# Stored low parts of the input projection's weights, and where the output weights' low parts are made

**Profile.** The page is one execution under the profiler, slowest core; times in us unless marked ns, Lnnn a source line. Parts: engine busy times, 40 slices in busy tenths (PEclk is TensorE's granted clock), DMA queues, the critical chain, the costliest instruction groups (busy, mean ns, idle before and its releaser), DMA issues.

```text
span 549.4 us, 8816 instructions
## 1 busy us (share of the span) xinstructions
PE 529.0 (96%) x3278; PEld 463.3 (84%) x3278; DVE 451.1 (82%) x665; ACT 331.2 (60%) x522; POOL 96.3 (18%) x142
## 2 busy tenths in 40 slices
PE   7996998899999999999999999999999999999995
PEld 6883676676778999999999999999999989899984
DVE  4997579786688789977997899879978998988765
ACT  6785656656464655665457656654586566576642
POOL 5305515265320000000040000000500000140003
PEclk9999899999999999999999999999999999999998
DMA  8323011300120342233333212333332123323602
GB/s 256 112 95 116 0 58 39 115 2 0 77 78 1 116 154 81 111 116 116 116 116 107 81 51 109 116 116 116 115 115 78 54 92 146 112 85 112 210 2 76
DMA packets 12858, 51.71 MB, mean 94 GB/s; under 512 B 1680, under 2 KB 1680, under 8 KB 9744
## 3 DMA queue, kind: packets, MB, share of 16 engines
q1 hardware_dynamic: 12816, 51.16, 27.1%
HBM read 49.05 MB, written 2.10 MB: 93 GB/s over the span
## 4 chain that ended last, share of the span: by engine, by line
PE 85%; DVE 6%; issue 3%; ACT 2%; DMA 2%; POOL 1%; SPq 0%; POOLq 0%; ACTq 0%; DVEq 0%
PE bank L499 26%; PE bank L501 26%; PE bank L500 26%; DVE xbc L1288 3%; PE bank L506 2%; PE bank L612 1%; PE bank L616 1%; DMA down_raw<-in_firsts_w 1%; PE bank L602 1%; PE bank L622 1%; DMA resid<-in_x 1%; DVE pair_lo L1254 1%; ACT junk L869 1%; PE bank L592 1%; PE bank L598 1%
## 5 line engine op out<-in xcount | busy, mean ns | idle before, releaser
L499 PE MATMUL bank<-t_hi,pair_hi 128*128 128x256 f32 x276 | 78.1, 283 | 1.6 <-issue 0.9
L499 PE MATMUL bank<-act_hi,pair_hi 128*128 128x512 f32 (+1 forms) x204 | 73.0, 358 | 6.5 <-issue 3.7
L501 PE MATMUL bank<-t_hi,pair_lo 128*128 128x256 f32 x276 | 77.4, 281 | 0.0
L500 PE MATMUL bank<-t_lo,pair_hi 128*128 128x256 f32 x276 | 77.3, 280 | 0.0
L499 PE MATMUL bank<-down_hi,g_hl 128*128 128x512 f32 x196 | 76.9, 392 | 0.1
L501 PE MATMUL bank<-down_hi,g_hl 128*128 128x512 f32 x196 | 76.7, 392 | 0.0
L500 PE MATMUL bank<-down_lo,g_hl 128*128 128x512 f32 x196 | 76.6, 391 | 0.0
L501 PE MATMUL bank<-act_hi,pair_lo 128*128 128x512 f32 (+1 forms) x204 | 70.2, 344 | 0.0
L500 PE MATMUL bank<-act_lo,pair_hi 128*128 128x512 f32 (+1 forms) x204 | 70.0, 343 | 0.0
L1006 ACT ACTIVATE down_hi<-down_raw 128x1024 fp32r<-128x1024 f32 (+1 forms) x23 | 24.0, 1042 | 70.7 <-PE bank L501 70.7
L450 POOL TENSOR_SCALAR rstd<-mv 128x1 f32<-128x1 f32 x12 | 5.3, 445 | 303.5 <-DVE mv L1624 302.7
(11 more groups left out here) (201 smaller groups left out, 1341.2 us busy)
## 6 DMA issues: line engine op xcount, KB each, us to landing
raw<-in_units SPq DMA_DIRECT2D x24, 1024.0 KB, 4.8
down_raw<-in_downs SPq DMA_DIRECT2D x22, 512.0 KB, 3.3
pair_raw<-in_pairs SPq DMA_DIRECT2D x14, 512.0 KB, 3.5
resid<-in_x SPq DMA_DIRECT2D x8, 256.0 KB, 6.0
down_raw<-in_firsts_w SPq DMA_DIRECT2D x8, 256.0 KB, 4.6
out<-resid SPq DMA_DIRECT2D x8, 256.0 KB, 3.2
ln_b<-in_ln SPq DMA_DIRECT2D x1, 256.0 KB, 3.6
down_raw<-in_downs SPq DMA_DIRECT2D x1, 256.0 KB, 2.6
```

What stands on the lines that cost most here:

```text
L499: pe.matmul(dst, w_hi, m_hi, start=start, stop=False, skip_group_check=shared)
L500: pe.matmul(dst, w_hi, m_lo, start=False, stop=False, skip_group_check=shared)
L501: return pe.matmul(dst, w_lo, m_hi, start=False, stop=stop, skip_group_check=shared)
```

**Timings so far.**

| what | value |
|---|---|
| median of 3 runs | 548.27 us (547.78 to 549.82) |
| the profiled execution's own time, and its span | 551.43 us, 549.4 us |
| TensorE matmul busy | 529.0 us (96%) |
| VectorE busy | 451.1 us (82%) |
| ScalarE busy | 331.2 us (60%) |
| GpSimd busy | 96.3 us (18%) |
| TensorE busy in 45 to 60 us, granted clock | 10.99 of 15 us, 0.89 |
| TensorE busy in 75 to 90 us, granted clock | 13.51 of 15 us, 1.00 |
| TensorE busy in 90 to 105 us, granted clock | 12.77 of 15 us, 1.00 |
| TensorE busy in 105 to 120 us, granted clock | 15.00 of 15 us, 1.00 |

**Reference program.**

```python
h   = rmsnorm(x, ln1_w)
z, xs, Bs, Cs, dt = split(h @ w_in.T)        # the input projection
xBC = silu(conv4(concat(xs, Bs, Cs)) + conv_b)
y   = chunked_scan(xBC, softplus(dt + dt_bias), A, D) * silu(z)
h   = x + y @ w_out.T
h   = h + (silu(n2 @ gate_w.T) * (n2 @ up_w.T)) @ down_w.T     # n2 = rmsnorm(h, ln2_w)
x   = layernorm(x + h)
x   = layernorm(x + (silu(x @ W_gate.T) * (x @ W_up.T)) @ W_down.T)
```

**Change tried.** The low parts of the first half's five pairs are written to a buffer in device memory after VectorE has made them, and read back for the second half; VectorE makes low parts only for the first half and the MLP's pairs. VectorE waits for a store before it overwrites the buffer. The next pair's raw weights may now be loaded once ScalarE has read the former ones. GpSimd's four subtractions for the output weights go to VectorE, and the loads and roundings of blocks 2 and 3 stand later.

```diff
+            def save_rest(u):
+                sp.wait_ge(plo, u + 1)
+                sp.dma_start(rests[u], pair_lo[:, u % 2, :, :, :].bitcast(F32)).then_inc(rest_saved[u % 2], 16)
+            def load_rest(u):
+                c = u - IN_PAIRS
+                sp.wait_ge(in_ps, 2 * c + IN_COUNT - 1 if c < 2 else IN_COUNT + 2 * c - 1)
+                if c < 2:
+                    sp.wait_ge(rest_saved[u % 2], 16 * ((u - 2) // 2 + 1))
+                sp.wait_ge(rest_saved[c % 2], 16 * (c // 2 + 1))
+                sp.dma_start(pair_lo[:, u % 2, :, :, :].bitcast(F32), rests[c]).then_inc(rest_in[u % 2], 16)
...
-            for u in range(2, U0 + 2):
-                load_pair(u, u % IN_PAIRS if u < U0 else IN_PAIRS + u - U0, u % 2)
-                if u == 9:
-                    sp.dma_start(ln_b[:, :], ln2.to_broadcast([P, DM])).then_inc(ln2_in, 16)
-                if u == 7:
-                    load_down(2, 2, 0)
-                    load_down(3, 3, 1)
+            for u in range(2, IN_PAIRS + 2):
+                load_pair(u, u % IN_PAIRS, u % 2)
+                save_rest(u - 2)
+                if u >= IN_PAIRS:
+                    load_rest(u)
+            load_pair(IN_PAIRS + 2, 2, 1)
+            load_down(2, 2, 0)
+            load_down(3, 3, 1)
+            load_pair(IN_PAIRS + 3, 3, 0)
+            sp.dma_start(ln_b[:, :], ln2.to_broadcast([P, DM])).then_inc(ln2_in, 16)
+            load_rest(IN_PAIRS + 2)
+            load_pair(IN_PAIRS + 4, 4, 1)
+            load_rest(IN_PAIRS + 3)
+            load_pair(U0, IN_PAIRS, 0)
+            load_rest(IN_PAIRS + 4)
+            load_pair(U0 + 1, IN_PAIRS + 1, 1)
...
             tri_times_a(0)
-            out_weight_lo(0)
-            out_weight_lo(1)
             tri_times_a(1)
             decays(0)
-            out_weight_lo(2)
-            out_weight_lo(3)
...
             exps(0)
-            split_down(0, 2, wo_hi[:, 2, :])
-            split_down(0, 3, wo_hi[:, 3, :])
             leave_between(-1, 4)
...
+                if it == 0:
+                    split_down(0, 2, wo_hi[:, 2, :])
+                    split_down(0, 3, wo_hi[:, 3, :])
...
             def pair_rest(i, c):
                 dve.wait_ge(phi, i * 2 + (c + 1))
+                if 2 <= c < IN_PAIRS:
+                    dve.wait_ge(rest_saved[c % 2], 16 * (c // 2))
...
-                if i and i % 2 == 0:
+                if i and i % 2 == 0 and IN_PAIRS + i // 2 + 1 >= U0:
                     pair_rest(0, IN_PAIRS + i // 2 + 1)
...
-            pair_rest(0, 5)
-            pair_rest(0, 6)
             attention(0)
+            out_weight_rest(0)
+            out_weight_rest(1)
...
+                if it == 0:
+                    out_weight_rest(2)
+                    out_weight_rest(3)
```

More of the change, by code:

```diff
@@ L67, with build @@
 ATANH = [1.0 / (2 * n + 1) for n in range(8)]
-def build(nc, x, pairs, firsts_w, units, downs, cols, rows, ln2, out):
+def build(nc, rests, x, pairs, firsts_w, units, downs, cols, rows, ln2, out):
     ctx = ExitStack()
@@ L229, in build @@
         down_in = [sem(f"down_in{i}") for i in range(2)]
+        rest_saved, rest_in = ([sem(f"{n}{i}") for i in range(2)] for n in ("rest_saved", "rest_in"))
         zeroed, masks, ones_rdy, diag_rdy, nega_rdy, aexp_rdy = map(
@@ L283, in load_pair @@
             def load_pair(u, tile, slot):
-                wait(sp, plo, u - 1)
-                sp.dma_start(pair_raw[:, slot, :, :, :], pairs[tile]).then_inc(pair_in[slot], 16)
+                if u - 2 < IN_PAIRS:
+                    wait(sp, plo, u - 1)
+                elif u - 2 < U0:
+                    sp.wait_ge(phi, u - 1)
+                else:
+                    sp.wait_ge(plo, IN_PAIRS + u - 2 - U0 + 1)
+                sp.dma_start(pair_raw[:, slot, :, :, :], pairs[tile]).then_inc(pair_in[slot], 16)
+            def save_rest(u):
[8 more added lines that the diff above has]
+                sp.dma_start(pair_lo[:, u % 2, :, :, :].bitcast(F32), rests[c]).then_inc(rest_in[u % 2], 16)
             def load_down(v, tile, slot):
@@ L403, in _ @@
                                ALU.mult).then_inc(diag_rdy, 1)
[L405 to L409, removed]
             def tri_times_a(n):
@@ L534, in project @@
                     pe.wait_ge(first_lo, 1)
+                elif i and half == 0:
+                    pe.wait_ge(plo, u + 1)
                 elif i:
-                    pe.wait_ge(plo, u + 1)
+                    pe.wait_ge(phi, u + 1)
+                    pe.wait_ge(rest_in[u % 2], 16 * ((u - IN_PAIRS) // 2 + 1))
                 if half == 0:
@@ L644, in gate_up @@
             def gate_up(c, j):
-                pe.wait_ge(plo, c + U0 + 1)
+                pe.wait_ge(plo, c + IN_PAIRS + 1)
                 pe.wait_ge(h2t_lo, CPH)
@@ L1257, in pair_rest, with out_weight_rest @@
                                   ALU.subtract).then_inc(plo, 1)
-            def down_rest(i, c, hi, lo):
-                dve.wait_ge(dhi, i * 2 + (c + 1))
-                dve.tensor_tensor(lo, down_raw[:, c % 2, :], f32(hi), ALU.subtract).then_inc(dlo, 1)
+            def out_weight_rest(v):
+                dve.wait_ge(dhi, v + 1)
+                dve.tensor_tensor(wo_lo[:, v, :], down_raw[:, v % 2, :], f32(wo_hi[:, v, :]), ALU.subtract)\
+                    .then_inc(dlo, 1)
             def x_norm(c):
@@ L1475, in weight_sums @@
                 if n == 0:
-                    dve.wait_ge(plo, U0 + STEPS - 1 + part)
+                    dve.wait_ge(plo, IN_PAIRS + STEPS - 1 + part)
                 if part == 0:
@@ L1777 @@
     out = nc.dram_tensor("out", (NCH, P, DM), F32, kind="ExternalOutput").ap()
-    build(nc, *args, out)
+    rests = nc.dram_tensor("pair_rests", (IN_PAIRS, P, 2, KT, P), F32, kind="Internal").ap()
+    build(nc, rests, *args, out)
     result = run_bass_kernel_spmd(nc, [arrays], core_ids=[0])
```

**After the run.** Change in run time: -1.1%.

| | before | changed |
|---|---|---|
| median | 548.02 us (4 executions, 547.42 to 549.82) | 542.38 us (4 executions, 542.14 to 542.95) |
| ratio to before, 95% interval | | 0.9893 [0.9869, 0.9918] |
| the profiled execution's own time, and its span | 551.43 us, 549.4 us | 542.38 us, 540.7 us |
| TensorE busy | 529.0 us | 527.1 us |
| VectorE busy | 451.1 us | 446.3 us |

The changed kernel is faster, by 5.6 us in the medians, within the forecast's range.

What follows compares the result with a forecast made beforehand. TensorE, 96% busy, was taken to bound the kernel, with only its gaps between 36 and 165 us to win. The terms 1.8 + 2.7 + 1.4 + 1.5 + 1.4 summed to 8.8 us; forecast 539.8 us, range 537.0 to 544.5.

Steps and rivals of the forecast that it cites:

- TensorE bounds the kernel, and only its gaps between 36 and 165 us are to be won: TensorE is 96% busy, without gaps from 105 us on; its gaps between 36 and 165 us sum to about 8.5 us.
- The taps beside GpSimd: Three VectorE convolution taps before a token low part: 5.87 us becomes about 4 without GpSimd's output-weight subtractions, winning 1.8 us.
- The gap of 2.7 us before the second half's first tile: TensorE waits for ScalarE, held by the output weights' load and rounding before emptying the dt tile; both move, winning 2.7 us.
- The clock would no longer fall behind that gap: First seven matmuls behind the 2.7 us gap took about 0.43 us a step instead of 0.23, clock 0.89; 1.4 us won.
- ScalarE may wait about 1 us near 45 us: The first low part's read stands ahead of a raw load in one in-order queue, so ScalarE may wait about 1 us.
- The gap of 1.5 us near 88 us: First "issue" gap, ending with VectorE's low part at 88.61 us; the stored part arrives well before, so 1.5 us is won.
- The gap of 2.2 us near 98 us: Second "issue" gap, ending at 99.36 us: 1.4 us won; TensorE then waits for ScalarE's bank, behind softplus steps and silus.
- VectorE's new work: VectorE loses five subtractions of 1.2 us and gains four of about 0.7, off the path.
- Stores and reads could be late for the tiles: Strongest way to end slower: each second-half tile waits a few microseconds for its low part, the clock falls; about 553 us.

**Why the prediction was right, and where its sum was not.**

The measured gain is 5.6 us in the medians (548.02 to 542.38 us); 8.8 us had been summed, and 539.8 us forecast. The direction and the range, 537.0 to 544.5 us, held; the time missed the forecast by 2.6 us. Two terms of the sum, 2.7 and 1.4 us, were sized on one long execution of 551.43 us and then taken off a median of 548.27 us, and a loss of 1.4 us that had been foreseen was left out.

The main cause of the gain is that VectorE's low-part subtractions no longer delay the second half's tiles: two gaps of TensorE, 1.5 us near 88 us and 2.2 us near 98 us, together 3.7 us, are in both traces of the kernel before, and in that of the kernel with only the output-weight work moved (546.74 us against 549.31), and in none with stored low parts. With the low parts stored, GpSimd left at its work and the output-weight loads issued early enough, the kernel took 543.62 us against 548.90. What each part is worth depends on the order in which they are added: beside those stored low parts the move of the output-weight work is worth 1.2 us more (543.62 to 542.38 us).

It was not run whether VectorE's work itself or only its place in VectorE's list makes the two gaps. The changed kernel issues the reads into the same two buffers at 70.89 and 81.36 us, while the kernel before starts the subtractions that fill them at 85.11 and 95.86 us (second trace), so the same subtractions placed earlier in the list might also have closed the gaps, without any store.

Point by point:

- **TensorE bounds the kernel, and only its gaps between 36 and 165 us are to be won.** Right, but for a part of 0.4 us that the waits do not account for (below). A landmark on VectorE, the product of a chunk with its gate, comes 1.0 us earlier for the first chunk than in the second trace of the kernel before, 3.2 us earlier for the third, 5.0 us for the fourth, and the whole span is 4.9 us shorter. Nothing is given back after 110 us. The fourth chunk's product, in the second trace of before and in the changed kernel:

```profile
110.23 0.68 DVE L1357 TENSOR_TENSOR y<-bank,zs 128x512 f32<-128x512 f32 x1
```

```profile
105.20 0.68 DVE L1384 TENSOR_TENSOR y<-bank,zs 128x512 f32<-128x512 f32 x1
```

- **The taps beside GpSimd would take about 4 us and not 5.87, worth 1.8 us.** Right: 4.06 us, and TensorE's gap fell from 2.1 to 0.3 us. With GpSimd's subtractions put back the taps took 5.87 us again and the gap was 2.2 us. In the kernel before, the first tap, recorded as starting 0.05 us ahead of GpSimd's product with the triangle (1.90 us), took 2.50 us against 0.76 us alone. The Trainium skill, "SBUF — State Buffer", section "SBUF: two separate sides", says that a VectorE instruction with two SBUF inputs and a GpSimd instruction that reads SBUF exclude one another for whole instructions, and that the one that starts first goes through; by that rule the first tap's 1.7 us more are the wait for GpSimd's instruction, and the trace agrees in the length of the wait, but by the recorded starts VectorE was first. The next two taps took 1.68 and 1.65 us beside GpSimd subtractions of 1.71 us each, where a GpSimd sum of the same size took 1.29 us elsewhere. Both engines were slowed there, by less than a whole instruction, and for these the measurement decides against the rule.
- **The gap of 2.7 us before the second half's first tile would go.** It went, but it was mis-sized. It was read from one execution in which the load of the output weights took 5.6 us. In a second trace of the unchanged kernel (547.62 us) that load took 3.5 us and the same gap was 0.7 us. Of this term only 0.7 us is in an execution like the second.
- **The clock would no longer fall behind that gap, 1.4 us.** Mis-sized for the same reason: in the second trace of the kernel before the clock stayed at 1.00 behind the gap, so this term is 0 there. Of 26 executions of before, 10 had a mean granted clock of 0.997 or 0.998, as the second trace has, and took 547.5 to 548.3 us; 16 had 0.991 to 0.995 and took 548.8 to 551.6 us. The median of the comparison, 548.02 us, lies among the times of the first group, so it most likely had no 1.4 us to give. Where in the untraced executions the clock was low is not known.
- **ScalarE may wait about 1 us near 45 us, as a read stands ahead of a raw load.** Foreseen, and then left out of the sum of 8.8 us; 548.27 less 8.8 is 539.5 us, and the forecast stood only 0.3 us above it. It was the step that failed most clearly: ScalarE waited 1.51 us and TensorE 1.4 us behind it. With that raw load alone put ahead of the read, the kernel took 540.76 us and the gap was gone.
- **The gap of 1.5 us near 88 us would go.** Right.
- **The gap of 2.2 us near 98 us would go only in part, 1.4 us.** It went wholly. The step held that ScalarE would be late in emptying a bank because of the softplus. But GpSimd's product after the softplus had run beside one of the subtractions that were removed, and became 1.0 us shorter. ScalarE's scaling of the tokens (`xs`), which needs what GpSimd computes behind that product (`to_end`), then waited 2.92 and not 3.97 us, and what ScalarE does behind it, up to emptying the bank, came that much earlier. That this 1.0 us decided it is argued from these rows; no run took it alone.

GpSimd's product, VectorE's subtraction beside it and ScalarE's scaling in the second trace of before:

```profile
85.11 1.23 DVE L1254 TENSOR_TENSOR pair_lo<-pair_raw,pair_hi 128x1024 fp32r<-128x1024 f32 x1
...
85.16 2.94 POOL L416 TENSOR_TENSOR r_hl<-tri,a_hl 128x1024 fp32r<-128x1024 f32 x1 [2.84 <-DVE a_hl L1329]
...
88.78 1.28 ACT L944 ACTIVATE xs<-bx,to_end 128x128 f32<-128x128 f32 x4 [3.97 <-issue]
```

The same product and scaling in the changed kernel:

```profile
84.16 1.90 POOL L440 TENSOR_TENSOR r_hl<-tri,a_hl 128x1024 fp32r<-128x1024 f32 x1 [2.83 <-DVE a_hl L1356]
...
86.74 1.28 ACT L967 ACTIVATE xs<-bx,to_end 128x128 f32<-128x128 f32 x4 [2.92 <-issue]
```

- **VectorE's new work lies off the path.** Nearly: the first two output-weight subtractions took 2.98 us beside GpSimd, and TensorE's wait for the dt sums behind them was 0.6 us against 0.2 before. With GpSimd keeping this work (the kernel of 543.62 us) the wait was 0.4 us, so at most about 0.2 us belongs to it.
- **Stores and reads could be late for the tiles and make the kernel slower.** No tile waited for a stored low part, with 5.2 MB moved. Yet the queue's order was the risk, in another way than named: with the stored parts alone in the changed kernel's order, the kernel took 551.19 us, because two unrelated loads stood behind a read that waits for TensorE, and 543.62 us with these loads ahead of it. The output-weight part protects the changed kernel from this, as it asks for those blocks later.

Summed anew from the traces without a fall of the clock: 1.8 for the taps, 0.7 for the load, 3.8 for the two gaps, less 1.4 for the new wait and 0.4 for the dt sums, 4.5 us; the spans differ by 4.9 us and the times by 5.2 (547.62 to 542.38 us). The remaining 0.4 us of the spans is not attributed. Nearly all errors of the sum went one way: 2.0 and 1.4 us too much for the load and the clock, 1.4 and 0.4 us left out for the two waits, against 0.8 us too little for the second gap. The time still lies in the range because the range reached 4.7 us above the forecast.

**What to carry to other kernels.**

A gap that ends with a DMA should be sized from more than one execution, or at least checked against the median: here the profiled execution took 551.43 us and the median was 548.0, and 3.4 us of the sum hung on the difference. When transfers are added to an in-order queue, list for every transfer behind a new wait when it is needed; a read that waits for TensorE held up loads that could have gone 4 and 7 us earlier, and moving one load was worth 1.6 us, moving two 7.6 us. A forecast loss that carries "may" still needs a place in the sum. Two parts of a change that look independent may share such a queue, so one part alone can be worse than neither.

**What the runs showed of the hardware.**

The granted clock fell to its lower level (1.2 of 2.4 GHz) in some executions of one and the same kernel and not in others. In the first trace of before it fell towards the end of a gap of 2.7 us, and the matmuls of the next 3 us came 0.43 us apart and not 0.23. With a gap of 4.9 us, in the kernel with stored low parts alone, the mean clock was 0.59 for the next 7 us. The gaps of 1.4 to 2.4 us past the kernel's start were followed by no fall in any trace. The Trainium skill, "TensorE: Matmul & The Clock Gate", section "Loop structure matters more than you think", says that a long wait for DMA between matmuls lets TensorE go cold; both gaps, of 2.7 and 4.9 us, go back to a late load through ScalarE, and the traces agree.

The clock is also at its lower level in the last 2 to 5 us of every trace, where TensorE has no work left, as here in the changed kernel. That costs TensorE nothing and lowers the mean clock, so a mean clock of 0.996 need not mean lost time.

```profile
536.00:538.00 2.00, 0.00 (x0) 0.00 (x0) 1.26 (x4) 0.94 (x2) 0.81 (x2) 0.52 0.69 260
```

The gap before the second half's first tile is not the whole of the spread. The kernel with the output-weight part alone has no gap over 2.2 us there, and its times still part in two: three of its ten executions, at 0.998, took 544.5 to 545.0 us and seven, at 0.992 to 0.995, 546.5 to 548.3 us. In its trace the clock fell in the first 12 us, among the short matmuls and gaps of the start; the granted clock of these stretches is the third figure from the end:

```profile
5.00:7.00 2.00, 1.52 (x12) 1.28 (x11) 0.75 (x1) 0.72 (x2) 0.00 (x0) 1.00 0.92 321
7.00:10.00 3.00, 1.75 (x11) 1.51 (x10) 1.90 (x4) 2.81 (x8) 2.29 (x7) 0.81 0.95 298
10.00:12.00 2.00, 2.00 (x12) 1.95 (x10) 2.00 (x4) 0.94 (x2) 1.21 (x1) 0.50 1.04 402
```

The changed kernel starts with the same instructions on TensorE, and its two traces show no fall there; its eight executions lie within 0.9 us. Whether that is chance stays open.
